# Waits of the query-weight and query-input loads at the head of the attention stage

### What is the reference?

```python
# x: (16, 4096, 1024); for each sequence
q = x @ WQ;  k = x @ WK;  v = x @ WV
scores = jnp.einsum('bsd,btd->bst', q, k) / jnp.sqrt(dk)
scores = jnp.where(causal, scores, -jnp.inf)
x = layernorm(x + jnp.einsum('bst,btd->bsd', softmax(scores), v))
# then, for all tokens: a router (32 experts, 4 chosen) and a gated FFN
# (32 experts of 128 columns and a shared one of 512), all experts computed
x = layernorm(x + ffn(x))
```

### Which lines change?

The buffer of WQ now waits for the writers and readers of WK alone, instead of for everything recorded so far. Slot 0 of the attention stage's `xT` waits for the writers and readers of slot 2 of the K and V stage, and, in the second sequence, of the first sequence's slot 0; slot 1 waits only for its own users in the sequence before. All other buffers of the attention stage keep the full guard.

```diff
@@ -258,6 +258,7 @@
     prev_wqbB = None
+    prev_xqB = None
     for b in range(NB):
@@ -351,8 +352,13 @@
         guard2 = B.all_toks()
-        wqbB = _Buf(guard2)
-        xtqBB2 = [_Buf(guard2), _Buf(guard2)]
+        wqbB = _Buf(wkbB.w + wkbB.r)
+        if prev_xqB is not None:
+            pxq0 = prev_xqB[0].w + prev_xqB[0].r
+            pxq1 = prev_xqB[1].w + prev_xqB[1].r
+        else:
+            pxq0, pxq1 = [], []
+        xtqBB2 = [_Buf(xtqB_[2].w + xtqB_[2].r + pxq0), _Buf(pxq1)]
         QTB_ = _Buf(guard2)
@@ -663,6 +669,7 @@
                       xq0=xtqBB2[0])
+        prev_xqB = xtqBB2
```

### What does the profiler show before the change?

The page is one execution under the profiler, slowest core; times in us unless marked ns, Lnnn a source line. Parts: engine busy times, 40 slices in busy tenths (PEclk is TensorE's granted clock), DMA queues, the critical chain, the costliest instruction groups (busy, mean ns, idle before and its releaser), DMA issues.

```text
span 5721.8 us, 62168 instructions; the slowest of 8 cores (5667.3 to 5721.8 us)
## 1 busy us (share of the span) xinstructions
PE 4841.6 (85%) x23008; PEld 2235.6 (39%) x23456; DVE 1752.4 (31%) x3048; ACT 758.5 (13%) x1507; POOL 407.5 (7%) x549
## 2 busy tenths in 40 slices
PE   6957777758767777736999999999999979999999
PEld 2423333324333333323444444444444434444444
DVE  2323332313233333234333332233333312222222
ACT  0012222210022222211111111111111110000000
POOL 0000000000000000000111111111111100000000
PEclk9978999979978999967999999999999989999999
DMA  4142221123232110143666665456665634444443
GB/s 68 26 104 63 54 56 32 35 55 49 45 89 70 52 45 30 35 136 77 135 133 133 131 131 111 101 136 136 133 140 135 134 101 135 141 136 149 149 133 103
DMA packets 375638, 551.59 MB, mean 96 GB/s; under 512 B 229552, under 2 KB 262576, under 8 KB 373424
## 3 DMA queue, kind: packets, MB, share of 16 engines
q0 software_dynamic: 241296, 303.17, 26.9%
q1 hardware_dynamic: 134048, 244.43, 13.0%
HBM read 480.53 MB, written 160.43 MB: 112 GB/s over the span
## 4 chain that ended last, share of the span: by engine, by line
PE 75%; DVE 9%; DMA 6%; issue 5%; ACT 3%; DVEq 0%; POOL 0%; another core or an unknown queue 0%; ACTq 0%; SPq 0%; POOLq 0%
PE pp L851 8%; PE pp L995 8%; PE pp L863 8%; PE pp L849 8%; PE pp L993 7%; PE pp L861 7%; PE pp L559 5%; PE pp L555 5%; PE pp L445 4%; PE pp L412 4%; DMA arena<-gw 3%; DMA arena<-xT 2%; PE pp L315 2%; PE pp L317 2%; PE pp L339 2%
## 5 line engine op out<-in xcount | busy, mean ns | idle before, releaser
L851 PE MATMUL pp<-arena 128*128 128x512 bf16 x2304 | 881.3, 383 | 9.8 <-DMA arena<-gw 4.6
L863 PE MATMUL pp<-arena 128*128 128x512 bf16 x2304 | 873.2, 379 | 4.9
L849 PE MATMUL pp<-arena 128*128 128x512 bf16 x2212 | 846.3, 383 | 32.2 <-DMA arena<-gw 30.7
L861 PE MATMUL pp<-arena 128*128 128x512 bf16 x2211 | 838.0, 379 | 0.0
L995 PE MATMUL pp<-arena 128*128 128x512 bf16 x2048 | 777.5, 380 | 4.3
L993 PE MATMUL pp<-arena 128*128 128x512 bf16 x1967 | 747.0, 380 | 35.5 <-DMA arena<-sas 35.5
L555 PE MATMUL pp<-arena 128*128 128x512 bf16 x999 | 431.6, 432 | 108.3 <-ACT arena L542 103.4
L445 PE MATMUL pp<-arena 128*128 128x512 bf16 (+3 forms) x2267 | 476.7, 365 | 54.4 <-ACT arena L470 33.3
L888 DVE TENSOR_TENSOR arena<-arena,pp 128x512 f32<-128x512 f32 x256 | 176.0, 688 | 1128.5 <-PE pp L863 1128.5
L559 PE MATMUL pp<-arena 128*128 128x512 bf16 x1040 | 450.7, 433 | 26.4 <-DVE arena L504 8.4
L870 ACT ACTIVATE arena<-pp 128x512 f32<-128x512 f32 x288 | 172.0, 597 | 1722.9 <-PE pp L851 1718.3
(11 more groups left out here) (100 smaller groups left out, 4119.6 us busy)
## 6 DMA issues: line engine op xcount, KB each, us to landing
arena<-ws POOLq DMA_DIRECT2D x256, 512.0 KB, 5.7
hps<-arena SPq DMA_DIRECT2D x128, 512.0 KB, 3.0
arena<-hps POOLq DMA_DIRECT2D x16, 4096.0 KB, 22.0
arena<-xT POOLq DMA_DIRECT2D x32, 1024.0 KB, 10.9
arena<-x SPq DMA_DIRECT2D x64, 512.0 KB, 4.2
x1s<-arena SPq DMA_DIRECT2D x64, 512.0 KB, 2.9
arena<-x1s SPq DMA_DIRECT2D x64, 512.0 KB, 5.1
y<-arena SPq DMA_DIRECT2D x64, 512.0 KB, 3.1
```

The source lines that it names most:

```text
L849: inst = e.matmul(p[0][:, :], st, x1tr_sl(h, k, n0l, n0l + 512), start=(k == 0), stop=(k == KD - 1))
L851: inst = e.matmul(p[1][:, :], st, x1tr_sl(h, k, n0l + 512, n0l + 1024), start=(k == 0), stop=(k == KD - 1))
L861: inst = e.matmul(p[2][:, :], st, x1tr_sl(h, k, n0l, n0l + 512), start=(k == 0), stop=(k == KD - 1))
L863: inst = e.matmul(p[3][:, :], st, x1tr_sl(h, k, n0l + 512, n0l + 1024), start=(k == 0), stop=(k == KD - 1))
```

### How long did it take before?

| | before |
|---|---|
| median of 3 runs | 5727.5 us (5721.9 to 5836.77) |
| the profiled execution | 5723.33 us |
| its span, slowest core | 5721.8 us |
| spans of the 8 cores | 5667.3 to 5721.8 us |
| TensorE matmul busy | 4841.6 us (85%) |
| VectorE, ScalarE, GpSimd busy | 1752.4, 758.5, 407.5 us |
| mean granted TensorE clock, slowest core | 0.936 |
| chain of work that ended last | PE 75%, DVE 9%, DMA 6%, issue 5%, ACT 3% |

### What did the forecast say?

TensorE's wait ahead of Q for WQ and xT was taken to lie wholly on the chain; 30 + 25 us of pauses and 4 us of slow start make 59 us, from 5727.5 to 5669 us, range 5650 to 5695.

### What happened to the run time?

Change in run time: -0.99%.

The changed kernel takes 0.9901 of the time of the one before, with a 95% interval of 0.9887 to 0.9915: 5661.6 to 5666.1 us in four runs, where the kernel before takes 5714.3 to 5727.5 us. That is some 56 us less.

The account below looks back on a forecast made before the run.

Parts of the forecast that it names:

- The sum: Whole kernel: 30 + 25 + 4 = 59 us less, about 1.0%, from 5727.5 to 5669 us.
- The two pauses: TensorE's idle time ahead of Q, 31.8 and 26.7 us: 30 us go in the first sequence, 25 in the second.
- The loads would run under V at no cost: End of K and V: WQ and xT, issued some 28 us before V ends, run under V matmuls; no work added.
- The residue: Pause left ahead of Q: about 2 us in the first sequence, 1.5 us (the PSUM eviction) in the second.
- The slow start of Q: First Q matmuls at full clock: 25 take 5.4 us, not 6.97, and 38 take 8.2, not 11.22; another 4 us.
- The danger that was named: Without pauses, mean clock 0.90 for 0.936: matmuls grow some 190 us, net about 5860 us; slower by over 2%: 0.02.

### Why was the prediction right?

**Main cause.** Ahead of Q, in each sequence, TensorE stood still for 28.4 and 26.5 us (mean of eight cores) until WQ and the first columns of xT had landed, because GpSimd issued them only after the last V eviction. Both places in the arena had been free for 28 us and more. With the change WQ is issued 0.6 us after the last K matmul and xT 0.5 us behind it, and both land under V; each pause is 0.9 us, ended by a PSUM eviction. The kernel went from about 5720 to about 5664 us (0.9901 of before). With the pauses brought back in part by other guards, the time came back with them: pauses of 29.0 us in all gave 5693 us (only WQ's wait loosened), of 30.2 us 5695 us (both waits, in the first sequence only), of 22.0 us 5680 us (WQ held until the V matmuls of the seventh of eight chunks), and of 57.0 us 5718 us (only xT's waits loosened).

**The sum, forecast at 59 us: 56 us came.** The time was forecast at 5669 us and is 5664. That it lies below the forecast although less was gained is due to the base: the forecast started from 5727.5 us, the median of three runs, and the mean is 5720.

**The two pauses, forecast at 30 and 25 us: right.** They lost 27.4 and 25.6 us on the mean of eight cores before, and 30.9 and 25.8 us on the core that the forecast was read from (31.8 and 26.7 us, less 0.9). That core had the longest first pause of the eight, so the forecast is 2 us above the mean; the time is that of the slowest core, though, and the total held.

**The loads would run under V at no cost: right.** K and V took 228.4 us before and 228.6 us after on the same four cores.

**The residue, 2 us in the first and 1.5 us in the second sequence: too large.** The forecast took 29.2 us from WQ's issue to the landing of xT, against 27.7 us of V. That was the slowest core, with 31.8 us the longest pause of the eight; from WQ's issue to the first Q matmul of the first sequence the other seven cores took 23 to 27 us in the kernel before. Under V the two took 22.2 to 25.2 us in the first sequence and 20.5 to 25.5 us in the second on die 0, no core had to wait for them, and what is left is VectorE's eviction of the last V tile alone, 0.9 us. One difference on the queues: in the pause of before two loads of x tiles (1 MB together, packets from 286.5 to 294.0 us on core 0) ran beside WQ, whose own packets began at 289.5, 4.8 us after its issue; in the changed kernel xT lands before them (272.4 us on core 0, x from 279.6), and WQ's packets begin 1.2 us after its issue there. How much of the time this gives was not tested. The margin is thin all the same: with the change in the first sequence alone one core's xT landed 0.6 us before V ended.

**The slow start of Q, forecast at 4 us: the size was right where it was looked for, and part of it was given back behind.** Windows of core 0 of the kernel before (length; busy us and count of matmuls, of weight loads, of VectorE, ScalarE, GpSimd; granted TensorE clock, share of the DMA engines, GB/s):

```profile
282.00:311.00 29.00, 0.42 (x2) 0.00 (x0) 1.29 (x2) 0.00 (x0) 2.31 (x3) 0.60 0.88 154
311.00:315.00 4.00, 3.46 (x9) 1.26 (x10) 0.00 (x0) 0.00 (x0) 0.00 (x0) 0.52 1.06 177
315.00:320.00 5.00, 5.00 (x25) 2.25 (x23) 0.00 (x0) 2.96 (x4) 0.00 (x0) 1.00 0.09 15
...
326.00:332.00 6.00, 2.77 (x23) 1.57 (x21) 0.91 (x4) 1.17 (x4) 0.00 (x0) 1.00 0.00 0
332.00:345.00 13.00, 5.00 (x26) 2.46 (x25) 6.69 (x16) 2.17 (x8) 1.04 (x1) 0.63 0.27 89
...
333.00:335.00 2.00, 0.83 (x5) 0.49 (x6) 0.32 (x2) 0.72 (x3) 0.00 (x0) 1.00 0.00 0
335.00:337.00 2.00, 1.62 (x7) 0.52 (x5) 1.41 (x2) 0.00 (x0) 0.00 (x0) 0.59 0.00 0
```

and of core 0 of the changed kernel:

```profile
277.00:281.00 4.00, 3.32 (x16) 1.58 (x17) 1.13 (x2) 0.80 (x1) 0.00 (x0) 1.00 0.39 72
...
291.00:298.00 7.00, 3.20 (x21) 1.75 (x18) 1.37 (x6) 1.06 (x3) 0.00 (x0) 0.83 0.00 0
298.00:311.00 13.00, 5.81 (x24) 2.82 (x25) 6.22 (x15) 2.17 (x8) 1.04 (x1) 0.63 0.26 90
...
295.50:297.50 2.00, 1.93 (x9) 1.15 (x9) 0.07 (x2) 0.00 (x0) 0.00 (x0) 0.51 0.00 0
```

While TensorE stood still its granted clock fell to 0.60 as the mean of the window, and Q began at 0.52, near the lower of the two levels (1.2 GHz), and was at the full 2.4 GHz a few microseconds later. The Trainium skill says the same in "TensorE: Matmul & The Clock Gate", "What's actually happening": an idle engine's clock is halved, and activity releases it again. In the changed kernel Q starts at 1.00. Its 64 matmuls, first to last weight load, took 14.8 to 16.3 us before (eight cores) and 13.4 us after (die 0), by the means 1.9 us less in each sequence, 3.9 in all. (The forecast's own rows give 1.6 and 3.0 us, 4.6 in all, where it says 4.) But then come the scores and softmax of the first tile, with TensorE busy less than half of the time, and there the clock falls in both kernels: on core 0 it fell 8.7 us behind the Q group before (which ended at 326.8 us) and 4.4 us behind it after (ended at 291.2 us). In the first sequence it fell 6.0 us behind on the mean of eight cores before (3.2 to 8.8) and 4.1 us after (3.4 to 4.5, die 0), and from the end of the first Q group to the start of the second the clock was at the lower level for 20.6 and 22.6 us. In the second sequence the two kernels hardly differ (4.7 and 4.3 us behind; 21.7 and 21.3 us at the lower level). That same stretch took 30.5 to 31.8 us before (eight cores) and 31.5 to 32.1 after (die 0), by the means 0.9 us more in the first and 0.4 us more in the second sequence. The sooner fall goes with the 0.9 us; what the 0.4 us are is not shown. Over the whole attention stages 0.9 and 0.4 us remain (934.2 to 933.3 us and 934.6 to 934.2 us, eight cores before, four after; on the same four cores 1.1 us less and 0.4 us more), with 3 us between single cores, so that no more can be said than that less than the 3.9 us arrived.

**The danger that was named, that the pauses had kept the clock up and the kernel would get slower: did not show.** The cores' mean granted clock is 0.936 to 0.940 before and 0.940 to 0.941 after.

### What carries over to other kernels?

A guard that collects the last event of every engine is correct and easy, and it makes a load wait for work that never touches its place. At each stage boundary ask for every first load what its bytes really wait for, and what runs in between: here 27.7 us of matmuls stood between the two, as long as the loads took. And look at the order of issue on the one engine: a load that has been freed gains nothing while a guarded one stands ahead of it, so the gain of a set of guards is not the sum of theirs (the xT guards alone gave 0, WQ's alone half, both all).

### What did the runs show of the hardware?

Cores of a neighbouring pair do not wait alike. In the kernel before, core 0 began K at 53.5 us and its first pause ahead of Q was 29.1 us, core 1 began at 48.7 us and paused for 25.5 us; of cores 6 and 7 (48.6 and 53.3 us) the pauses were 26.2 and 28.4 us. With WQ held until the V matmuls of the seventh chunk it shows most: the cores that had begun K at 48.3 to 49.5 us paused for 8.5 to 10.7 us in the first sequence, their neighbours, some 4 us behind, for 15.4 to 17.1 us. In both kernels it is so in all four pairs. These times are counted from each core's own first instruction, so that whoever comes second finds the neighbour's transfers on the way is a reading that fits, and not shown. In the pause of before 4.47 MB landed on core 0, 154 GB/s at a DMA share of 0.88 (the window 282 to 311 us above): 3.43 MB from the casting loads of WQ and xT, and 1.05 MB from two loads of x that stay f32. The source of the first is f32 too and twice the size, so some 7.9 MB were read, 273 GB/s over the window, and some 320 GB/s from 289.5 us on, when only the casting loads were left or nearly so (an estimate from these bytes).

The Trainium skill, "HBM Reference", "Specifications (TRN2)", says that two cores share a stack's bandwidth and that each gets about 358 GB/s when both stream. Both figures lie under that, and no run here had one core of a pair loading alone, so the share as the cause of the difference is not shown.

The second thing is where an advantage of the clock goes. Taking away the two long pauses made the 64 matmuls behind each faster by 1.9 us, and the stretch of thin TensorE work that follows got slower by 0.9 and 0.4 us. In the first sequence the clock fell there sooner (4.1 in place of 6.0 us behind the matmuls, by the means); in the second it fell at nearly the same time.
